# Start-up order of loads, gathers and TensorE fillers in a four-layer conditioned residual kernel

**Profiler page.** One profiled execution on the slowest core, in us unless ns is written; L12 is line 12 of the kernel. 1 busy time (PEld: TensorE's weight loads), 2 busy tenths in 40 slices (PEclk: granted clock), 3 DMA queues, 4 the chain that ended last, 5 costly groups with the idle time before them and its releaser, 6 DMA issues.

```text
span 162.0 us, 2326 instructions; the slowest of 8 cores (145.4 to 162.0 us)
## 1 busy us (share of the span) xinstructions
PE 150.1 (93%) x800; PEld 120.1 (74%) x800; DVE 108.3 (67%) x230; ACT 69.9 (43%) x148; POOL 70.7 (44%) x96
## 2 busy tenths in 40 slices
PE   3949999999999999995999999999999998999990
PEld 2748555465688999985998969699998574897730
DVE  2088555618797697976557879883456778957781
ACT  4526840345666939227203645441333123356231
POOL 5277781473033103488836300258871951540110
PEclk9986988888888888887688888888888888888887
DMA  6679899999682291000000000000000000002003
GB/s 108 176 244 262 202 294 300 307 280 356 192 159 102 48 282 65 0 0 4 0 0 0 0 4 2 0 0 4 0 0 0 0 4 0 0 0 112 19 0 130
DMA packets 6525, 14.81 MB, mean 91 GB/s; under 512 B 690, under 2 KB 1202, under 8 KB 6514
## 3 DMA queue, kind: packets, MB, share of 16 engines
q1 hardware_dynamic: 4466, 8.13, 17.8%
q0 software_dynamic: 1776, 6.43, 12.7%
q10 hardware_dynamic: 272, 0.11, 0.4%
HBM read 13.62 MB, written 1.05 MB: 91 GB/s over the span
## 4 chain that ended last, share of the span: by engine, by line
PE 88%; DMA 5%; ACT 2%; SPq 1%; DVE 1%; issue 1%
PE bank L1324 35%; PE bank L1355 10%; PE bank L1495 8%; PE bank L1531 8%; DMA work<-in_x 5%; PE bank L1317 5%; PE bank L1509 3%; PE bank L1380 3%; PE bank L1375 3%; PE bank L1468 3%; PE bank L1585 2%; PE bank L1578 1%; PE bank L1540 1%; PE bank L1333 1%; DVE x2h L1004 1%
## 5 line engine op out<-in xcount | busy, mean ns | idle before, releaser
L1324 PE MATMUL bank<-x2h,wg_r 128*128 128x256 f32 x192 | 28.6, 316 | 0.9 <-DVE x2h L1004 0.9
L1324 PEld LDWEIGHTS bank<-x2h,wg_r 128*128 128x128 f32 x192 | 27.6, 228 | 1.3 <-DVE x2h L1004 1.1
L429 POOL TENSOR_TENSOR work<-work 128x448 f32<-128x448 f32 (+6 forms) x28 | 22.0, 786 | 6.9 <-DVE work L1057 4.7
L1057 DVE TENSOR_TENSOR work<-bank,work 128x512 f32<-128x512 f32 (+7 forms) x32 | 13.1, 451 | 11.5 <-PE bank L1468 8.5
L1317 PE MATMUL bank<-ident,work 128*128 128x128 f32 x64 | 11.9, 322 | 4.2 <-DMA work<-in_x 2.3
L1495 PE MATMUL bank<-gh,amath 128*128 128x512 f32 x48 | 15.0, 450 | 0.0
L1317 PEld LDWEIGHTS bank<-ident,work 128*128 128x128 f32 x64 | 8.7, 161 | 7.9 <-DMA work<-in_x 2.9
L1531 PE MATMUL bank<-wout_r,x2h 128*128 128x512 f32 x48 | 13.9, 445 | 0.0
L1324 PEld LDWEIGHTS bank<-th,wtemp_r 128*128 128x128 f32 x96 | 13.1, 218 | 0.6 <-issue 0.6
L1324 PE MATMUL bank<-x2h,wsoma_r 128*128 128x256 f32 x96 | 13.6, 304 | 0.0
L1324 PE MATMUL bank<-th,wtemp_r 128*128 128x256 f32 x96 | 13.6, 305 | 0.0
(11 more groups left out here) (199 smaller groups left out, 291.5 us busy)
## 6 DMA issues: line engine op xcount, KB each, us to landing
work<-in_x SPq DMA_DIRECT2D x4, 256.0 KB, 5.0
work<-in_L_cond_Wg SPq DMA_DIRECT2D x1, 1024.0 KB, 15.5
w_land<-in_L_cond_Wg SPq DMA_DIRECT2D x1, 1024.0 KB, 11.0
work<-in_L_cond_Wsoma SPq DMA_DIRECT2D x1, 1024.0 KB, 11.2
w_land<-in_L_cond_Wtemp SPq DMA_DIRECT2D x1, 1024.0 KB, 7.0
w_land<-in_L_cond_Wout SPq DMA_DIRECT2D x1, 1024.0 KB, 6.6
gamma_beta_t<-in_vec_rows SPq DMA_DIRECT2D x1, 512.0 KB, 7.5
out<-w_land SPq DMA_DIRECT2D x2, 256.0 KB, 2.1
```

The source lines that it names most:

```text
L429: g_.tensor_tensor(dst, dst, src, ALU.add).then_inc(S["acc_ready"], 1)
L1057: ins = v_.tensor_tensor(dst, src, g_q[p][:, 2 * half:2 * half + 2, :, 0:width], ALU.mult)
L1324: ins = mm(dst, weight[:, w_part, first_block + a, o * P:(o + 1) * P], act[:, x_part, a], start=(not onto and a + w_part + x_part == 0), s ...
```

**Starting point.**

| | value |
|---|---|
| time, median of 3 runs | 163.88 us (163.38 to 164.22) |
| profiled execution, its own time | 163.7 us |
| its span, slowest core (core 0) | 162.0 us |
| spans of cores 0 to 7 | 162.0, 160.4, 150.3, 147.1, 145.7, 148.9, 145.4, 147.7 us |
| granted TensorE clock of cores 0 to 7 | 0.817, 0.834, 0.989, 0.976, 1.000, 0.989, 0.998, 0.998 |
| TensorE busy on core 0 | 150.1 us (93%) |
| VectorE, ScalarE, GpSimd busy on core 0 | 108.3, 69.9, 70.7 us |
| chain of waits of core 0 | TensorE 88%, DMA 5%, ScalarE 2%, VectorE 1% |

**Task.**

```python
# layer 0: a weight matrix and a bias chosen by an id of each batch entry
x = x + einsum('bnh,boh->bno', x, weight[id0]) + bias[id0][:, None, :]
# layer 1: adapter chosen by a second id, residual inside, layer norm with gathered gamma, beta
h = relu(einsum('bsh,bha->bsa', x, W1[id1]) + b1[id1])
y = x + einsum('bsa,bah->bsh', h, W2[id1]) + b2[id1]
x = x + layernorm(y) * gamma[id1] + beta[id1]
# layer 2: causal moving averages of the gated input with 32 decays, mixed, gated, projected, normed
ctx = causal_ema(x, tau_ctx)
gated = x * sigmoid(concat(x, ctx) @ Wg.T + bg)
mod = 0.5 + sigmoid(gelu(x @ Wn1.T + bn1) @ cond_256.T + bn2)
temporal = sum_d softmax(cond_1024)[d] * causal_ema(gated * mod[..., d], tau[d])
out = (gelu(x @ Wsoma.T + bsoma) * sigmoid(temporal @ Wtemp.T + btemp)) @ Wout.T
x = x + layernorm(out) * gamma2 + beta2
# layer 3: a reflecting 5-point Laplacian with weights zX, zY, and a logistic term zR
x = x + zX * lap_x(x) + zY * lap_y(x) + zR * x * (1 - x)
```

**Change tried.** On the SyncE queue the loads of x blocks 2 and 3, of `blend` (moved there from ScalarE's queue) and of `wn1` now wait until the first half of block 0's gathered weights has landed; `wn1` moves behind the matrices, `wsoma` ahead of the x half of `wg`, and the store of block 3 ahead of that of block 2. GpSimd issues both halves of block 0's weights ahead of the vectors. TensorE drops two of three filler groups and runs layer 0 of block 0 right behind the first two turns of x. The lists of all engines are reordered, with the same steps in them otherwise. The diff, cut where only the order of later steps changes:

```diff
--- before.py
+++ after.py
@@ -265,6 +265,8 @@
                 sp.dma_start(ids_row[:, :], ids.rearrange("(o n) -> o n", o=1)).then_inc(S["ids_loaded"], 16)
 
             def load_x(b):
+                if b >= 2:
+                    sp.wait_ge(S["w0_loaded_0_0"], 16)
                 sp.dma_start(xs[:, b], x[b:b + 1].rearrange("a t c -> (a t) c")).then_inc(S[f"x_loaded_{b}"], 16)
 
             def load_matrix(n):
@@ -281,7 +283,12 @@
                 rows = vec_rows[vec_rows.shape[0] - VECS:vec_rows.shape[0] - VECS + 2].rearrange("(o r) c -> o (r c)", o=1)
                 sp.dma_start(gamma_beta_t[:, :], rows.to_broadcast([P, 2 * C])).then_inc(S["out_vectors_loaded"], 16)
 
+            def load_blend():
+                sp.wait_ge(S["w0_loaded_0_0"], 16)
+                sp.dma_start(bl_raw[0:D, :], blend).then_inc(S["blend_loaded"], 16)
+
             def load_wn1():
+                sp.wait_ge(S["w0_loaded_0_0"], 16)
                 sp.dma_start(wn1_raw, wn1.rearrange("(a p) h -> p a h", p=P)).then_inc(S["wn1_loaded"], 16)
 
             def store(b):
@@ -294,19 +301,20 @@
             load_ids()
             load_x(0)
             load_x(1)
+            load_blend()
             load_x(2)
-            load_wn1()
             load_x(3)
             load_matrix(WG_CTX)
+            load_matrix(SOMA)
+            load_wn1()
             load_matrix(WG_X)
-            load_matrix(SOMA)
             load_matrix(TEMP)
             load_matrix(OUT)
             load_out_vectors()
             store(0)
             store(1)
+            store(3)
             store(2)
-            store(3)
             for r in range(2):
                 sp.wait_ge(S[f"out_stored_{r}"], 16 * NB // 2)
 
@@ -438,42 +446,41 @@
                 g_.tensor_tensor(nb_b[:, 1:C - 1], x3_b[:, 0:C - 2], x3_b[:, 2:C], ALU.add).then_inc(S["nb_ready"], 1)
                 g_.tensor_tensor(nb_b[:, 0:C:C - 1], x3_b[:, 1:C - 1:C - 3], x3_b[:, 1:C - 1:C - 3], ALU.add).then_inc(S["nb_ready"], 1)
 
+            make_pick()
             make_row_numbers()
-            make_pick()
             make_iotas()
             make_identity()
             gather_w0(0, 0)
+            gather_w0(0, 1)
             gather_vectors()
-            gather_w0(0, 1)
             gather_w0(1, 0)
-            make_rows_mat()
+            gather_w1(0)
             gather_w0(1, 1)
-            gather_w1(0)
-            gather_w0(2, 1)
-            mask_spread()
             gather_w0(2, 0)
-            gather_w0(3, 0)
             gather_w1(1)
             x1_plus_beta(0)
+            gather_w0(2, 1)
+            gather_w0(3, 0)
+            make_rows_mat()
+            gather_w0(3, 1)
+            rstd1(0)
+            x1_plus_beta(1)
             gather_w1(2)
-            rstd1(0)
-            gather_w0(3, 1)
-            x1_plus_beta(1)
+            gather_w1(3)
             x1_plus_beta(2)
-            gather_w1(3)
             rstd1(1)
+            x1_plus_beta(3)
+            mask_spread()
             rstd1(2)
-            x1_plus_beta(3)
-            x2_plus_beta(0)
             rstd1(3)
             state_weights(0)
             add_terms(0, 2)
             add_terms(0, 3)
             add_terms(0, 4)
             add_terms(0, 5)
+            state_weights_lo(0)
             add_terms(0, 6)
             add_terms(0, 7)
-            state_weights_lo(0)
             add_terms(0, 8)
             add_terms(0, 9)
...
@@ -508,7 +516,6 @@
 
             def load_consts():
                 act.dma_start(consts_t[:, :], consts).then_inc(S["consts_loaded"], 16)
-                act.dma_start(bl_raw[0:D, :], blend).then_inc(S["blend_loaded"], 16)
 
             def pick_copy():
                 act.wait_ge(S["pick_step"], 3)
@@ -725,123 +732,123 @@
             load_consts()
             load_vector_ids()
             logs()
-            pick_copy()
             x_turned(0)
             x_turned(1)
-            x_turned(2)
+            pick_copy()
             vector_hi()
-            exps()
             copy_ln(0)
             copy_ln(1)
+            x1_turned(0)
             copy_ln(2)
-            mod_weights()
-            x1_turned(0)
+            exps()
             relu(0)
+            x_turned(2)
             x1_turned(1)
-            x_turned(3)
             copy_ln(3)
             copy_ln(4)
+            x_turned(3)
+            relu(1)
             copy_ln(5)
-            relu(1)
-            x1_turned(2)
             x2_hi(0)
-            blend_hi()
-            x2_turned(0)
             hi_part(WG_CTX, 0)
             hi_part(WG_CTX, 1)
             hi_part(WG_CTX, 2)
+            x1_turned(2)
             hi_part(WG_CTX, 3)
+            x2_turned(0)
             relu(2)
             x2_hi(1)
+            copy_ln(6)
+            copy_ln(7)
             x1_turned(3)
+            blend_hi()
+            hi_part(SOMA, 0)
+            hi_part(SOMA, 1)
+            x2_turned(1)
+            mod_weights()
+            hi_part(SOMA, 2)
             hi_part(WG_X, 0)
-            x2_turned(1)
             hi_part(WG_X, 1)
             hi_part(WG_X, 2)
             hi_part(WG_X, 3)
...
@@ -1144,105 +1151,103 @@
                 v_.scalar_tensor_tensor(fin[b % 2], nb[b % 2], zt[:, b, 2:3], sq[b % 2], ALU.mult, ALU.add).then_inc(S["fin_ready"], 1)
 
             table_rows()
-            low_rows()
             exponents()
             empty_rows()
             vector_lo()
+            x1_row(0)
+            low_rows()
             blend_shifted()
             blend_softmax()
-            x1_row(0)
             decays()
+            x1_row(1)
             y_row(0)
             y_stats(0)
+            lap_factors()
             y_aggregate(0)
             centred(0)
-            x1_row(1)
-            lap_factors()
-            mod_weights()
             x2_row(0)
+            lap_matrices()
             x1_row(2)
             y_row(1)
             y_stats(1)
+            x2_lo(0)
             y_aggregate(1)
+            alphas_on_lo_rows()
             centred(1)
-            x2_lo(0)
+            lo_part(WG_CTX, 0)
             x2_row(1)
-            lo_part(WG_CTX, 0)
             lo_part(WG_CTX, 1)
+            x1_row(3)
             lo_part(WG_CTX, 2)
             lo_part(WG_CTX, 3)
-            x1_row(3)
             x2_lo(1)
+            blend_lo()
             y_row(2)
             y_stats(2)
-            alphas_on_lo_rows()
+            lo_part(SOMA, 0)
+            lo_part(SOMA, 1)
+            mod_weights()
+            lo_part(WG_X, 0)
+            lo_part(WG_X, 1)
+            lo_part(SOMA, 2)
+            lo_part(WG_X, 2)
+            lo_part(WG_X, 3)
+            ctx_sums(0, 0)
...
+            temporal_lo(2)
             out_stats(0)
             out_aggregate(0)
             out_centred(0)
             x3_row(0)
             temporal(3)
-            temporal_lo(2)
             temporal_lo(3)
             out_stats(1)
             out_aggregate(1)
             out_centred(1)
-            lap_sum(0)
             x3_row(1)
             soma_gate(1, 0)
             soma_gate(1, 1)
-            soma_gate(1, 2)
+            lap_sum(0)
+            final(0)
             soma_gate_lo(1, 0)
             soma_gate_lo(1, 1)
+            soma_gate(1, 2)
+            lap_sum(1)
             soma_gate_lo(1, 2)
-            final(0)
-            lap_sum(1)
             soma_gate(1, 3)
+            soma_gate_lo(1, 3)
             final(1)
-            soma_gate_lo(1, 3)
             out_stats(2)
             out_aggregate(2)
             out_centred(2)
...
@@ -1599,64 +1606,62 @@
 
             ids_broadcast()
             warm_up(2)
-            blend_turn()
             x_turn(0)
             x_turn(1)
-            x_turn(2)
-            x_turn(3)
-            warm_up(1)
-            warm_up(0)
-            spread_ln(0)
             l0(0, 0)
             l0(0, 1)
+            spread_ln(0)
             spread_ln(1)
+            x1_turn(0)
             spread_ln(2)
-            blend_rows()
-            x1_turn(0)
+            blend_turn()
             l0(1, 0)
+            x_turn(2)
             hidden(0)
             spread_ln(3)
             spread_ln(4)
+            blend_rows()
+            l0(1, 1)
             adapter(0)
-            l0(1, 1)
+            x1_turn(1)
+            x_turn(3)
             l0(2, 0)
-            x1_turn(1)
+            hidden(1)
+            spread_ln(5)
             l0(2, 1)
-            spread_ln(5)
-            hidden(1)
             x2_turn(0)
             adapter(1)
+            x1_turn(2)
             spread_ln(6)
-            x1_turn(2)
+            spread_ln(7)
             l0(3, 0)
+            l0(3, 1)
             hidden(2)
             x2_turn(1)
-            l0(3, 1)
-            spread_ln(7)
+            x1_turn(3)
             adapter(2)
-            x1_turn(3)
             gate_ctx(0, 0)
+            gate_ctx(0, 1)
             hidden(3)
             mod_hidden(0)
             adapter(3)
             mod(0)
-            gate_ctx(0, 1)
```

(119 more changed lines are left out.)

**Effect.** New time over old: 0.9188, so faster.

The changed kernel takes 150.05 us (149.38 to 151.03, 6 runs) against 163.80 us (163.01 to 164.22, 6 runs): ratio 0.9188, 95% interval 0.9107 to 0.927. Every execution of the kernel before whose clocks were recorded (29 of them, over all experiments) had at least one pair of cores at a mean clock of 0.81 to 0.84, so that clock is part of its normal time and not a disturbance to be set aside.

A forecast was written before the change was run, and what follows sets the result against it. The prediction took TensorE on the slowest core, at a granted clock of 0.81, as the bound. It summed 163.9 - 3.2 (earlier hidden product) + 1.0 (pieces now following it) - 0.5 (lists and tail) = 161.2 us, range 158.0 to 163.9.

The forecast's parts named there:

- the same two cores would set the time again at a clock of 0.81: Slowest cores, TensorE: granted clock 0.81 from 20 us on, expected to stay, so only TensorE work and layer 0's start count.
- Fillers, 3.28 us on the chain: TensorE ahead of layer 0: two filler groups taken out, 3.28 us, not all gain since the chain then meets data.
- The hidden product of block 0: TensorE, after the first adapter weight: start moves from 22.72 to about 19.5 us, 3.2 us earlier.
- the adapter weight: First adapter gather: issue moves from 15.23 to about 11 us, landing 8.1 to 11.5 us later, at 19 to 22 us.
- the vector split: Start of the kernel: ended at 14.8 us before and can hardly end earlier.
- layer 0's row of block 0: TensorE, first layer: closes at about 15 us instead of 19.1 us, following the vector split.
- the block of x that landed at 10.8 us before: Start of TensorE's chain: taken as the third x block, after whose arrival the waits are nearly all matmuls.
- Lists, 0.5 us of gain: Reordered lists and the tail, together: 0.5 us of gain.
- Later gathers have slack on this core: Gathers after the first adapter weight, slowest core: they have slack; no gain of their own was counted.
- its other side: Adapter weight lands at 22 us or later, nothing gained, turns and a stall cost 1.0 us: 164.9 us; slower by over 0.5%: 0.12.

**Why the prediction was wrong on the size, and near on the start.**

**The step that failed was that the same two cores would set the time again at a clock of 0.81.** The prediction took that clock as given and counted only TensorE work and the start. But the low clock belonged to the kernel's own start. Before, each of 29 executions had at least one pair of cores at a mean clock of about 0.83, called limited here (75 of 116 pairs), and not always the same pairs; after, none in six (0 of 24). In the profiled executions the slowest core went from 162.0 us at 0.817 to 148.0 us at 0.988, while the cores that had kept their clock hardly moved (median 147.4 us of six cores, then 147.2 us of eight). Between 162.0 us and 150.3 us, the slowest core at full clock before, lie 11.7 us of the 14.0 us by which the slowest span shrank. This is the main cause of the outcome.

**What in the change does it: the start, not the lists behind it.** With the old start (four turns of x, two filler groups, then layer 0; old loads and gathers) put into the changed kernel, and the rest of its lists kept, it took 165.53 us and all six executions had a limited pair. With those old loads and gathers alone, and the new start of TensorE, it took 153.03 us and no pair in 16 was limited. In the kernel before, taking out the two filler groups (eight products of the identity with itself) alone gave 153.35 us, with one limited pair in 16: about three quarters of the whole gain from two lines. What two lines of the identity times itself change, besides their own 3.3 us, is the speed of what follows: with them the first eight 512-column matmuls of layer 0 took 3.59 to 4.22 us, without them 5.07 to 6.11 us. In the profiled execution before, the clock left 1.00 for 0.81 at 19.0 to 19.4 us, 4 us behind the first of the eight. That this speed is what brings the low clock on is not shown.

**What stays open.** Fillers put back into the changed kernel didn't bring the low clock back: 151.61 us, no limited pair in 16, though layer 0 ran at full speed. Nor, in all but one of 16 pairs, did the old start with the new loads, where layer 0 ran at full speed but from 22.9 to 27.7 us (161.14 us). Nor did bridging the idle time behind it (152.14 us), nor layer 0 in one piece out of six filler groups (155.08 us, 3.60 to 3.67 us for the eight on six cores). That last one with the old loads had 2 limited pairs in 20, on another chip. So the new start keeps the clock for a reason beyond the missing fillers, and fillers with a full-speed layer 0 are not sufficient. The kernel before with its later gathers held back, so that the DMA engines were idle during layer 0, still had 4 of 20 pairs limited: traffic during layer 0 isn't necessary. How closely the two cores of a pair start together could matter (0.14 us apart in the limited pair of the profiled execution before, 0.47 us in that of the old start with the new lists), but pairs 0.04 and 0.05 us apart kept their clock in the same executions. These are times by each core's own first instruction, how far those lie apart isn't recorded, and it was not isolated. With four to six executions of each, a share of one pair in 16 isn't told from none.

**The terms of the sum, at full clock.**
- Fillers, 3.28 us on the chain: back in the changed kernel they cost 151.61 - 150.05 = 1.6 us, as part of them fills a wait for the gathered weights.
- The hidden product of block 0 (the first product with an adapter weight), from 22.72 to about 19.5 us: measured 19.11 us on core 0, 19.3 to 20.8 us on the others. The time came out about right, but partly by luck. The forecast had it wait for the adapter weight, gathered from about 11 us and landing after 8.1 to 11.5 us. The gather was issued at 9.04 us and the adapter gathers landed after 6.6 to 9.7 us on core 0, so that four cores came to the product straight from their other matmuls, and the other four waited 0.4 to 0.5 us for the weight. Likewise the vector split, said to end at 14.8 us at the earliest, ended at 13.3 us, and layer 0's row of block 0 closed at 14.9 us (forecast about 15) since its eight matmuls took 5.22 us at the lower speed instead of 3.60 us. And the block of x that landed at 10.8 us before was the fourth, not the third.
- Lists, 0.5 us of gain: without fillers and with old loads the old lists took 153.35 us (153.08 us without the one limited execution) and the new, with the early layer 0, 153.03 us, which is no gain that can be told from the spread of about 1 us. Under the old start the new lists were 2.6 us worse than the kernel before (165.53 against 162.96 us): the median core at full clock took 148.9 us against 147.5 us, and the median core at the low clock 163.3 us against 160.8 us, so the lists cost time at either clock.
- "Later gathers have slack on this core" undervalued the new order of loads and gathers: with the old one the changed kernel took 153.03 us, 3.0 us more, at full clock on all cores.
- Much of the earlier start is given back by 57 us, on the cores at full clock. Timeline of TensorE, core 6 of the kernel before, then core 0 of the changed one:

```profile
21.90 1.05 PE L1375 MATMUL bank<-work,w_land 128*128 128x128 f32 x8
...
41.78 3.10 PE L1324 MATMUL bank<-x2h,wg_r 128*128 128x256 f32 x24
...
57.24 0.63 PE L1468 MATMUL bank<-ms,blend_r 128*128 128x256 f32 x4
```

```profile
19.11 1.06 PE L1382 MATMUL bank<-work,w_land 128*128 128x128 f32 x8
...
40.26 5.81 PE L1331 MATMUL bank<-x2h,wg_r 128*128 128x256 f32 x48
...
49.18 1.13 PE L1387 MATMUL bank<-w_land,work 128*128 128x512 f32 x2 [0.80 <-ACT work L554]
...
51.73 5.69 PE L1331 MATMUL bank<-x2h,wg_r 128*128 128x256 f32 x48 [0.76 <-DVE bank L1017]
57.26 0.38 PE L1414 MATMUL bank<-ident,work 128*128 128x128 f32 x2
57.40 0.71 PE L1475 MATMUL bank<-ms,blend_r 128*128 128x256 f32 x4
```

The lead is 2.8 us at the hidden product, 1.5 us at the first gate product, and none at the chunk weights: two waits of 0.8 us for ScalarE and VectorE took the last of it. Those two were nearer to binding than TensorE's full row of busy digits showed.

**The range had no case for it.** It reached down to 158.0 us, and its other side was that nothing is gained (164.9 us). That six of the eight cores with the same work ended at 145 to 150 us stood in the table, and a kernel that kept all eight there was a case to price, at about 150 us.

**What to carry to other kernels.**

When some cores run the same program at a lower granted clock from one moment on, find that moment on each of them and what TensorE did in the microseconds ahead of it, and price both outcomes: here about 12 us hung on the first 19 us. Try the start without fillers, and read every core's clock over several executions, as the effect is a share of executions and not a fixed cost. The fillers themselves gain little where the engine would wait for data anyway: in the new order they cost 1.6 us.

**What the runs showed of the hardware that was not expected.**

- Cores fell in pairs (0 and 1, 2 and 3, 4 and 5, 6 and 7), and not by die; up to four pairs in one execution, one in another, of the same kernel.
- In the profiled execution before, cores 0 and 1 held 0.81 from about 19 us to their ends at 160.4 us or later, also from 80 to 120 us, where the DMA share was 0.00; the one exception is a spell on core 0 at 0.50 from 77 to 79 us. Dense stretches at full clock (20 us in a row at TensorE 20.00 of 20.00 us busy, granted 1.00, on core 0 of the changed kernel from 70 to 90 us) didn't bring it on:

```profile
70.00:90.00 20.00, 20.00 (x146) 1.00 0.00 1
```

- The Trainium skill, TensorE: Matmul & The Clock Gate (section Seeing it yourself), advises to budget 1.95 GHz for sustained all-core dense matmul. The changed kernel ran at mean granted clocks of 0.974 to 1.000 on all eight cores in six of six executions, which is near 2.4 GHz, and the runs above show that for this kernel it depends on how it starts.
- The recorded clock can read 1.00 while TensorE runs slower. Without the fillers, windows of core 0 and of core 1 (us, busy and instructions, granted clock, DMA share, GB/s):

```profile
15.00:17.00 2.00, 2.00 (x3) 0.50 1.04 277
```

```profile
15.00:17.00 2.00, 2.00 (x4) 1.00 0.85 231
```

The eight matmuls in this stretch took 5.90 us on core 0 and 6.11 us on core 1. In these first 20 us the length of a known matmul tells the speed better than the recorded clock.
